# The second-output biases of graph B: summed on GpSimd in place of TensorE products

**Profile.** One profiled execution on the slowest core, in us unless ns is written; L12 is line 12 of the kernel. 1 busy time (PEld: TensorE's weight loads), 2 busy tenths in 40 slices (PEclk: granted clock), 3 DMA queues, 4 the chain that ended last, 5 costly groups with the idle time before them and its releaser, 6 DMA issues.

```text
span 121.1 us, 2493 instructions; the slowest of 8 cores (120.5 to 121.1 us)
## 1 busy us (share of the span) xinstructions
PE 114.8 (95%) x887; PEld 105.9 (87%) x887; DVE 79.5 (66%) x345; ACT 73.7 (61%) x149; POOL 19.9 (16%) x41
## 2 busy tenths in 40 slices
PE   5996899999999999999999999999999999999990
PEld 2486789999999999999989999889988999999990
DVE  0416899999986748798894592886497004858172
ACT  4470461669999999999786685357746552223500
POOL 5220242583220200024220000040020000000000
PEclk9999999999999999999999999999999999999999
DMA  3699999820000000000000000000000000002002
GB/s 118 139 247 286 334 307 313 311 122 0 5 3 0 0 0 5 0 3 0 5 0 0 0 0 5 0 0 0 0 3 3 5 0 0 0 0 88 4 0 87
DMA packets 4428, 7.25 MB, mean 60 GB/s; under 512 B 448, under 2 KB 3776, under 8 KB 4160
## 3 DMA queue, kind: packets, MB, share of 16 engines
q1 hardware_dynamic: 4128, 6.83, 18.6%
q10 hardware_dynamic: 288, 0.26, 0.6%
HBM read 6.56 MB, written 0.52 MB: 59 GB/s over the span
## 4 chain that ended last, share of the span: by engine, by line
PE 84%; DMA 7%; DVE 5%; SPq 1%; issue 1%; DVEq 0%
PE wide_a L504 12%; PE wide_b L504 10%; PE up L350 10%; PE up L352 9%; PE up L351 9%; DMA adj_a<-in_adj 7%; PE wide_a L488 6%; PE wide_b L488 6%; PE wide_b L408 3%; PE wide_a L548 3%; PE wide_b L548 3%; DVE xs_b L1238 2%; PE wide_a L408 2%; PE wide_a L531 1%; PE up L472 1%; PE tr_a L370 1%
## 5 line engine op out<-in xcount | busy, mean ns | idle before, releaser
L853 ACT ACTIVATE hid<-up,later 128x256 f32<-128x256 f32 (+1 forms) x64 | 36.7, 579 | 22.5 <-PE up L352 20.6
L1238 DVE SCALAR_TENSOR_TENSOR xs_b<-wide_b,wsel_b,xs_b 128x128 f32<-128x128 f32 x30 | 8.5, 345 | 13.7 <-PE wide_b L504 13.7
L504 PEld LDWEIGHTS wide_a<-raw_dn,hid 128*128 128x128 f32 x128 | 16.1, 191 | 0.9
L504 PE MATMUL wide_a<-raw_dn,hid 128*128 128x128 f32 x128 | 16.4, 275 | 0.0
L504 PEld LDWEIGHTS wide_b<-raw_dn,hid 128*128 128x128 f32 x120 | 14.2, 192 | 0.4
L504 PE MATMUL wide_b<-raw_dn,hid 128*128 128x128 f32 x120 | 14.4, 275 | 0.0
L296 POOL TENSOR_TENSOR rstd_a<-var_a,half 128x2 f32<-128x2 f32 x8 | 5.7, 715 | 28.2 <-DVE var_a L1041 28.2
L296 POOL TENSOR_TENSOR rstd_b<-var_b,half 128x2 f32<-128x2 f32 x8 | 5.8, 721 | 27.7 <-DVE var_b L1041 27.7
L488 PE MATMUL wide_b<-raw_0dn,hid 128*128 128x128 f32 x64 | 9.3, 276 | 0.0
L488 PE MATMUL wide_a<-raw_0dn,hid 128*128 128x128 f32 x64 | 9.2, 278 | 0.0
L1238 DVE SCALAR_TENSOR_TENSOR xs_a<-wide_a,wsel_a,xs_a 128x128 f32<-128x128 f32 x32 | 9.0, 344 | 0.1
(11 more groups left out here) (255 smaller groups left out, 255.6 us busy)
## 6 DMA issues: line engine op xcount, KB each, us to landing
adj_a<-in_adj SPq DMA_DIRECT2D x2, 512.0 KB, 8.9
adj_b<-in_adj SPq DMA_DIRECT2D x2, 512.0 KB, 10.9
raw_up<-in_w1up SPq DMA_DIRECT2D x1, 1024.0 KB, 13.6
raw_dn<-in_w1dn SPq DMA_DIRECT2D x1, 1024.0 KB, 15.3
raw_0up<-in_w0up SPq DMA_DIRECT2D x1, 512.0 KB, 10.3
raw_0dn<-in_w0dn SPq DMA_DIRECT2D x1, 512.0 KB, 11.6
later<-in_later SPq DMA_DIRECT2D x1, 471.0 KB, 11.3
first<-in_first ACTq DMA_DIRECT2D x2, 128.0 KB, 3.6
```

The costliest lines, as they stand in the source:

```text
L504: return mm(summed_in(g, u // PER_E1, t), hid[:, n % HELD, at], raw_dn[:, u * D:(u + 1) * D], start=start, stop=stop, skip_group_check=True)
L853: act(hid[:, n % HELD, at], up[n % 2][:, at], func, bias=col(bias, u, u + 1), scale=sign).then_inc(hid_ok, 1)
L1238: last = v.scalar_tensor_tensor(xs[g][:, t], summed_in(g, e, t), wsel[g][:, t, e:e + 1], xs[g][:, t], ALU.mult, ALU.add)
```

**Timings so far.**

| what | value |
|---|---|
| time, three runs | 122.89, 123.36, 126.55 us (median 123.36) |
| the profiled execution | 122.9 us, span 121.1 us |
| TensorE (PE) busy | 114.8 us, 95% |
| VectorE (DVE) busy | 79.5 us, 66% |
| ScalarE (ACT) busy | 73.7 us, 61% |
| GpSimd (POOL) busy | 19.9 us, 16% |
| share of the chain that ended last | PE 84%, DMA 7%, DVE 5% |
| granted TensorE clock | 0.998 to 1.000 on all cores |

**Task.**

```python
x = x + gnn0(layernorm(x), adj)      # aggregation by adj, then a product and relu
x = x + ffn0(layernorm(x))           # 32 experts, the best one
x = x + gnn1(layernorm(x), adj)      # attention over neighbours
x = x + ffn1(layernorm(x))           # 8 experts, the best two:

logits = xn @ Wr + br                                   # 8 per node
w      = softmax(top_k(logits, 2))
w_full = w spread over the 8 experts, 0 elsewhere
for e in range(8):
    h = gelu(xn @ W1[e] + b1[e])                        # 256 hidden
    y = y + (h @ W2[e] + b2[e]) * w_full[..., e, None]  # b2: the second output bias
```

**Patch.** For graph B alone the split of the shares, their transposes, their copy and the bias products go. A new load puts the 8 bias rows into every partition (128 x 4 KB, 512 KB in all), as the last load of SyncE's queue. GpSimd, behind its last small job (`ratio(B)`), multiplies each row by the nodes' shares and adds it up: 8 multiplications and 7 additions on 128x512 fp32, each waiting for the one before. VectorE adds the sum to `xs` between expert 6 and expert 7 of graph B; before, it added the products between experts 1 and 2. Graph A is left as it was. One of the two memsets of `w3` goes as well.

```diff
             load(eng, raw_dn[:, :], w1dn_d, w1dn_in)
+            lo, hi = LATER["b21"]
+            load(eng, b21_rows[:, :, :], later_d[0:E1, lo:hi].unsqueeze(0).to_broadcast([P, E1, D]), b21_in)
...
-            for g in range(G):
-                eng.memset(w3[g][:, :, :], 0.0).then_inc(pool_set, 1)
+            eng.memset(w3[:, :, :], 0.0).then_inc(pool_set, 1)
...
+            def bias_sums(g, e):
+
+                need("b21_in", b21_in, 16)
+                need("shares_ok", shares_ok, 1)
+                if e:
+                    need("bias_step", bias_step, e)
+                row = b21_rows[:, e].unsqueeze(1).to_broadcast([P, NT, D])
+                share = wsel[g][:, :, e:e + 1].to_broadcast([P, NT, D])
+                if e == 0:
+                    last = eng.tensor_tensor(bias1[:, :, :], row, share, ALU.mult)
+                else:
+                    eng.tensor_tensor(bpart[:, :, :], row, share, ALU.mult).then_inc(bias_part, 1)
+                    eng.wait_ge(bias_part, e)
+                    last = eng.tensor_tensor(bias1[:, :, :], bias1[:, :, :], bpart[:, :, :], ALU.add)
+                last.then_inc(bias_step, 1)
...
             ratio(B)
+            bias_sums(B, 0)
...
+            bias_sums(B, 7)
...
             down1(46)
-            turn_weights1(B)
             up_products(55)
             up_products(56)
             down1(47)
-            bias_products(B)
...
             activate(54)
-            weights1(B)
...
-                step(v.tensor_tensor(wsel[g][:, :, :], part1[g][:, 1], spread(inv1[g][:, :], E1), ALU.mult))
+                last = v.tensor_tensor(wsel[g][:, :, :], part1[g][:, 1], spread(inv1[g][:, :], E1), ALU.mult)
+                if g == A:
+                    step(last)
+                else:
+                    last.then_inc(shares_ok, 1)
+                    eng.wait_ge(shares_ok, 1)
...
+            def add_bias_sums(g):
+                eng.wait_ge(bias_step, E1)
+                if summed[g]:
+                    need(f"acc_ok{g}", acc_ok[g], summed[g])
+                step(v.tensor_tensor(xs[g][:, :, :], bias1[:, :, :], xs[g][:, :, :], ALU.add))
...
             accumulate(A, 5)
-            weight_parts(B)
             accumulate(B, 0)
             accumulate(A, 6)
             accumulate(B, 1)
-            add_biases(B)
             accumulate(B, 2)
...
             accumulate(B, 6)
+            add_bias_sums(B)
             accumulate(B, 7, range(0, HT))
             accumulate(B, 7, range(HT, NT))
```

More of the change, by code:

```diff
@@ L113, in build @@
         b21 = sb("b21", [P, D], BF16)
+        b21_rows = sb("b21_rows", [P, E1, D])
         bmid = sb("bmid", [P, D], BF16)
@@ L155, in build @@
         wsel = both("wsel", [P, NT, E1])
-        wrest = both("wrest", [P, 2, NT, E1])
-        w3, w3_t = both("w3", [P, NT, P], BF16), both("w3_t", [P, N], BF16)
+        wrest = sb("wrest", [P, 2, NT, E1])
+        w3, w3_t = sb("w3", [P, NT, P], BF16), sb("w3_t", [P, N], BF16)
+        bias1, bpart = sb("bias1", [P, NT, D]), sb("bpart", [P, NT, D])
         hid = sb("hid", [P, HELD, N])
@@ L206, in build @@
         lg1_ps, gap_ok, pow_ok = sems("lg1_ps"), sems("gap_ok"), sems("pow_ok")
-        w3_ok, w3_ps, w3_t_ok, bias_ps, res_ok = (
-            sems("w3_ok"), sems("w3_ps"), sems("w3_t_ok"), sems("bias_ps"), sems("res_ok"))
+        w3_ok, w3_ps, w3_t_ok, bias_ps = sem("w3_ok"), sem("w3_ps"), sem("w3_t_ok"), sem("bias_ps")
+        b21_in, res_ok = sem("b21_in"), sems("res_ok")
+        shares_ok, bias_step, bias_part = sem("shares_ok"), sem("bias_step"), sem("bias_part")
         far_ok, up_ps, hid_ok, down_ps = (sem(n) for n in (
@@ L213, in build @@
         BIASES_DONE = 12
-        POOL_SET = 7
+        POOL_SET = 6
         def part_of(n):
@@ L341, in _ @@
             ratio(B)
+            bias_sums(B, 0)
+            bias_sums(B, 1)
+            bias_sums(B, 2)
+            bias_sums(B, 3)
+            bias_sums(B, 4)
+            bias_sums(B, 5)
+            bias_sums(B, 6)
+            bias_sums(B, 7)
         @block.tensor
@@ L560, in turn_weights1 @@
             def turn_weights1(g):
-                eng.wait_ge(w3_ok[g], 1)
+                eng.wait_ge(w3_ok, 1)
                 for t in range(NT):
-                    last = nc.tensor.transpose(tr_b[g][:, t * P:(t + 1) * P], w3[g][:, t, :], ident_b)
-                last.then_inc(w3_ps[g], 1)
+                    last = nc.tensor.transpose(tr_b[g][:, t * P:(t + 1) * P], w3[:, t, :], ident_b)
+                last.then_inc(w3_ps, 1)
             def bias_products(g):
                 need("pool_step", pool_step, BIASES_DONE)
-                eng.wait_ge(w3_t_ok[g], 1)
+                eng.wait_ge(w3_t_ok, 1)
                 for t in range(NT):
                     at = slice(t * P, (t + 1) * P)
-                    last = mm(tr[g][:, at], w3_t[g][:, at], b21[:, :], start=True, stop=True)
-                last.then_inc(bias_ps[g], 1)
+                    last = mm(tr[g][:, at], w3_t[:, at], b21[:, :], start=True, stop=True)
+                last.then_inc(bias_ps, 1)
             eng.wait_ge(pool_set, 1)
@@ L838, in weights1 @@
             def weights1(g):
-                eng.wait_ge(w3_ps[g], 1)
-                act(w3_t[g][:, :], tr_b[g], ACT.Copy).then_inc(w3_t_ok[g], 1)
+                eng.wait_ge(w3_ps, 1)
+                act(w3_t[:, :], tr_b[g], ACT.Copy).then_inc(w3_t_ok, 1)
             def activate(n):
@@ L1211, in two_weights @@
                 step(v.tensor_tensor(part1[g][:, 1], part1[g][:, 0], one1[g][:, 0], ALU.add))
-                step(v.tensor_tensor(wsel[g][:, :, :], part1[g][:, 1], spread(inv1[g][:, :], E1), ALU.mult))
+                last = v.tensor_tensor(wsel[g][:, :, :], part1[g][:, 1], spread(inv1[g][:, :], E1), ALU.mult)
[4 more added lines that the diff above has]
+                    eng.wait_ge(shares_ok, 1)
             def weight_parts(g):
                 need("pool_set", pool_set, POOL_SET)
-                T = w3[g][:, :, 0:3 * PART].rearrange("p t (q r e) -> p t q r e", q=3, e=E1)
-                W, left = wsel[g], wrest[g]
+                T = w3[:, :, 0:3 * PART].rearrange("p t (q r e) -> p t q r e", q=3, e=E1)
+                W, left = wsel[g], wrest
                 def thrice(part, src):
@@ L1226, in weight_parts @@
                 step(v.tensor_tensor(left[:, 1], left[:, 0], T[:, :, 0, 1], ALU.subtract))
-                thrice(2, left[:, 1]).then_inc(w3_ok[g], 1)
+                thrice(2, left[:, 1]).then_inc(w3_ok, 1)
             summed = [0, 0]
@@ L1246, in add_biases @@
             def add_biases(g):
-                eng.wait_ge(bias_ps[g], 1)
+                eng.wait_ge(bias_ps, 1)
                 if summed[g]:
```

**After the run.** Run time went up by 0.97%.

| | before | changed |
|---|---|---|
| time, five runs each | median 123.17 us (122.66 to 126.55) | median 124.85 us (123.80 to 125.05) |
| ratio, 95% interval | | 1.0097 [1.0063, 1.0131] |
| the profiled execution | 122.9 us, span 121.1 | 123.8 us, span 122.0 |
| GpSimd busy | 19.9 us | 36.8 us |

The ratio is +1.2 us (0.0097 x 123.17). In all five executions of the changed kernel the four cores of die 0 showed a mean TensorE clock of 0.973 to 0.989. Three of the five executions before are those of the first table of times, so two were added for this comparison (123.17 and 122.66 us).

A forecast was written before the change was run, and what follows sets the result against it. TensorE was taken to bound the kernel until 116.41 us, with VectorE's tail after it. The late addition's +0.7 us less 0.45 us for removed TensorE operations gave +0.25 us: 123.5 us predicted, range 122.7 to 124.5.

The forecast's parts named there:

- The late addition costs its full length: Bias addition moved between experts 6 and 7 of graph B, inside VectorE's tail: adds its 0.7 us in full.
- The removed TensorE operations give back 0.46 us: Four transposes and four bias products leave TensorE, 0.23 us per group; expert 6 is ready about 0.45 us earlier.
- GpSimd's sums stay off the path: Fifteen GpSimd operations from 91.13 us: expected 20 us, ending near 111 us; off the path if done by about 117.2.
- The way to a much slower kernel: GpSimd operations stretched to 1.95 us, sums end at 120.4, final addition waits 3.2 us: 126.8 us; slower by over 2%: 0.06.
- The new 0.5 MB load delays nobody: The extra 0.5 MB load comes last of all loads and was claimed to delay nobody.
- +0.7 - 0.45 = +0.25 us: Whole kernel: late addition in VectorE's tail, +0.7 us, less earlier readiness of expert 6, 0.45 us, gives +0.25 us.

**Why the prediction was right in direction, and what it left out.**

The outcome. The changed kernel was first measured at ratio 1.0097, +1.2 us; +0.25 us had been forecast. Some 0.25 us is the cost of the code: a 0.7 us addition put into VectorE's tail, where VectorE no longer waits for TensorE, less what the removed TensorE operations give back. In two later comparisons on two chips, with the clock full in nearly all executions, the same kernel measured 1.0021 [1.0007, 1.0035] and 1.0029 [1.0006, 1.0051]. The remaining 0.9 us or so came with a lower TensorE clock. In the profiled execution the granted clock was 0.81 for some 6 us on all four cores of die 0 (cores 0 to 3). There a stretch of products took core 3, the slowest, 15.57 us, and core 4 of die 1 14.67 us for the same stretch at full clock. Die 1 was only 0.1 us longer than before, die 0 0.9 us. The clock's fall is seen within the execution in this one trace; of the other four there are the means, 0.973 to 0.989 on die 0.

- The late addition costs its full length: right. The prediction put +0.7 us for an addition of 0.69 us moved between the last two experts of graph B, where nothing but VectorE is waited for. Moving the addition alone, with everything else as before, cost 0.76 us (ratio 1.0062, 0.47 to 1.06 us), and the tail in its trace grew by 0.77 us. The changed kernel with the addition in a gap behind expert 4 measured 0.9969 on the same chip, and its tail was 0.75 us shorter. The changed kernel as it is was not run on that chip.
- The removed TensorE operations give back 0.46 us: right in kind, too low. In the traces TensorE and VectorE reach expert 6's sum 0.58 us sooner, counted from the last products ahead of the removed ones. The forecast priced the two groups of four operations at 0.23 us each; the next new product alone came 0.50 us sooner. With the addition out of the tail the kernel was 0.38 us faster than before, with an interval from 0.09 to 0.68 us. By the trace the code costs 0.76 - 0.58 = 0.18 us, within the intervals of both later comparisons.
- GpSimd's sums stay off the path: right. They were expected to end near 111 us and ended at 109.56, while the addition could start at 117.9. Added to the kernel before and left unused, they measured 1.0002 and 1.0000 on two chips. In the changed kernel, leaving fourteen of the fifteen operations out gave 1.0013 beside 1.0021, and 1.0023 beside 1.0029, no difference within the intervals.
- The way to a much slower kernel that was named, GpSimd and VectorE stretching each other, did not come in the changed kernel: a GpSimd multiplication took 1.05 us and an addition 1.27, against the 1.95 us with handover that it supposed. It is real all the same. With the sums added to the kernel before, VectorE's small steps that split the shares took 1.06 to 1.15 us in place of about 0.2, each until the GpSimd operation beside it had ended. The change removes exactly these steps for graph B, and what VectorE has left beside the sums kept its speed.
- The new 0.5 MB load delays nobody: right. It lies in the kernel with the unused sums as well (1.0002 and 1.0000), and the two big weight loads landed 13.6 and 15.3 us from issue before and after.
- What failed is the sum itself, "+0.7 - 0.45 = +0.25 us", as a forecast of the first comparison: it has no term for the clock. The trace before showed 0.998 to 1.000 on all cores, and the prediction took that for granted afterwards. The measured +1.2 us is nearly five times the sum, and the median of the five executions, 124.85 us, lies above the 124.5 at which the forecast range ends; by the ratio the time is 124.4 us (123.17 + 1.2), just inside. A lower clock is the only reason for the excess that the runs show.
- Not settled: why the clock fell in all five executions of the first comparison, while four of the five of the kernel before it took only 122.66 to 123.36 us. The tempting cause, GpSimd's 17 us of extra work in the same stretch, was not borne out on three chips afterwards. No execution there had a whole die at 0.97 to 0.99, with the sums or without. Six had a deeper fall, to 0.82 to 0.91: none of 20 with unused sums, one of 22 of the changed kernel, five of 75 of the kernel before. That the change tips a chip in a state like that of the first comparison isn't excluded: no later run met that state.

The Trainium skill (TensorE: Matmul & The Clock Gate, Part 1) tells of a peak-current limiter that takes a whole die to 13/16 of the clock, 81.2%, when several of its cores run dense matmuls, and holds it there while the load lasts. The trace agrees in the level, 0.81, and in that all cores of one die fell together while the other die stood at 1.00. It does not agree in how long it lasts: on core 3 the clock was back at 1.00 from 105 us on, with TensorE still busy all the time, and the kernel before, with the same dense products on all eight cores, showed 0.998 to 1.000. By that page the fall would belong to the die and its load and not to a wait in this kernel; no run here measures a current.

**What to carry to other kernels.**

Before work is taken from the bounding engine and given to an idle one, look where the result comes back: an addition of 0.7 us was free between two waits, and cost its whole length among the last operations. The same change with the addition two experts earlier was faster than before (0.9969), while as it stands it measured 1.0021 and 1.0029 on two other chips. So it is the place of the join that matters here, and not the new engine's speed.

Look also at what the engines already busy do beside the new work. Small VectorE steps that ran beside GpSimd's sums took over five times as long; here it cost nothing, as they had time to spare.

When the slowest of eight cores gets slower by a per cent, compare the dies first. A die at full clock gives the cost of the code, and a second chip tells whether the rest comes back there.

**What the runs showed of the hardware.**

- The granted clock can stand at 0.81 of 2.4 GHz, neither of its two levels 1.2 and 2.4 GHz, for some 6 us in the middle of unbroken products, and return by itself. 24 products of 128x128 then took 3.21 us in place of 2.68.
- A GpSimd multiplication of two broadcast operands on 128x512 fp32 took 1.05 us, and a plain addition of that size 1.27 us. The addition and the 0.41 us that a 128x128 subtraction took differ by 0.86 us for 384 elements, 2.2 ns each. The Trainium skill (GPSIMD Engine Reference, Elementwise — side-by-side cycle accounting) has 4497 ns for 2048 elements, 2.2 ns each as well: the trace agrees. VectorE's 0.69 us for the same size was about half.
- GpSimd operations of this kind hold up some VectorE operations and not others. With the sums beside them, VectorE's operations whose operands all lie in SBUF, on 128x32 fp32 and a conversion on 128x96, took 1.06 to 1.15 us on core 0 in place of 0.19 to 0.21, and ended with the GpSimd operation; that one took up to 1.35 us in place of 1.27. In both traces of the kernel with unused sums the two 128x32 operations took 1.05 to 1.15 us on all eight cores.
- VectorE's sums that read PSUM kept their speed beside the same GpSimd work: four of them on 128x128 took 1.11 to 1.13 us with it and 1.12 to 1.13 us before.
